# An opening norm moved into the attention, rows loaded before late weights, folding products spread, maxima in halves

## What was changed

- The opening becomes two generators. The decayed sum stays in `ffn0`; its last norm, `norm_opened`, runs in the attention after it, two steps behind each of the first softmax shifts.
- In the first block SyncE issues the second block's rows and context before the late weights, instead of behind them.
- `last_routing`: the products of a bias with the second weights are cut into pieces of 1, 1, 2 and 4 experts and set between other work of TensorE; the first column sums and the turn of the normed context come before the wait for `combT`.
- `experts1`: the first two groups of rows are loaded before the first experts' weights, and before the wait for the normed context. At the end of `experts1`, the combining of block 0 takes six steps instead of three behind group 7, and at group 8 the squares of group 9 and the rest of the combining come before group 8's first moments.
- Perceiver: the maximum over 128x1024 scores becomes two maxima over 128x512, and the exponentials of each half wait for their own.

```diff
             link(dve.tensor_tensor(x, x_in, part, ALU.add))
             yield
-            yield from layer_norm(dve, link, [(x, xn_next, t) for t in range(TILES)], by_pool=True)
+
+        def norm_opened(dve, link, i):
+
+            x = xa(i)
+            for n, _ in enumerate(layer_norm(dve, link, [(x, xn_next, t) for t in range(TILES)], by_pool=True)):
+                yield
+                if n == 2:
+                    yield
             dve.sem_inc(flow_a.opened, 1)
...
                 def _(sp):
-                    if i == 0:
-                        load_later_weights(sp)
                     sp.wait_ge(flow_a.opened, due(flow_a.opened, 1))
                     if more:
                         load_rows(sp, i + 1)
                     sp.wait_ge(context_a.turned, due(context_a.turned, 1))
                     if more:
                         load_context(sp, context_a, i + 1)
+                        if i == 0:
+                            load_later_weights(sp)
...
-                        if more and s == 19:
-                            give_root(pool, 4)
...
                         if s == 19:
-                            some(opening, 5)
-                        if s == 20:
                             run(opening)
...
-                    def bias_products(half):
-
-                        for e in range(4 * half, 4 * half + 4):
+                    def bias_products(first, last):
+
+                        for e in range(first, last):
...
-                        m.then_inc(products, 1)
+                        return m
...
                     wait_for(pe, prev.all_used)
+                    pe.wait_ge(weights_loaded, 16 * WEIGHTS)
+                    bias_products(0, 1)
                     routing.turn(pe)
                     context_c.turn(pe, banks[3])
+                    bias_products(1, 2)
                     routing.logits(pe)
                     context_c.keys(pe, banks[3])
-                    bias_products(0)
+                    bias_products(2, 4).then_inc(products, 1)
                     routing.rank(pe)
-                    bias_products(1)
+                    bias_products(4, 8).then_inc(products, 1)
                     for half in range(2):
                         later_values(pe, half)
+                    column_sums(0)
                     routing.turn_comb(pe)
+                    turn_normed_context(pe)
                     pe.wait_ge(routing.combT_ready, routing.value())
                     routing.bias(pe)
-                    column_sums(0)
-                    turn_normed_context(pe)
                     pe.wait_ge(bias_taken, 1)
                     column_sums(1)
...
                     sp.wait_ge(experts_known, 1)
-                    sp.wait_ge(context_c.taken, ahead(context_c.taken, 2))
-                    sp.wait_ge(kv2.kx_ready, ahead(kv2.kx_ready, TILES))
                     for g, tiles in enumerate(GROUPS):
...
+                        if g == 0:
+                            sp.wait_ge(kv2.kx_ready, ahead(kv2.kx_ready, TILES))
+                            for sem in scattered:
+                                sp.wait_ge(sem, 64 * BLOCKS)
+                            load_rows(0)
+                            load_rows(1)
+                            sp.wait_ge(context_c.taken, ahead(context_c.taken, 2))
                         for n in tiles:
...
-                            if n == 2:
-                                for sem in scattered:
-                                    sp.wait_ge(sem, 64 * BLOCKS)
-                                load_rows(0)
-                                load_rows(1)
...
-                        if g == LAST - 1:
-                            give_root(pool, 4)
                         pool.wait_ge(second_variance, since_routing(second_variance, g + 1))
                         pool.tensor_tensor(r2[:, 0:n], v2[:, 0:n], minus_half[:, 0:n], ALU.pow).then_inc(second_root, 1)
+                        if g == LAST - 2:
+                            give_root(pool, 4)
...
                     def rest_of(g, numbers):
                         first_scale(g, numbers)
-                        if g == LAST - 1:
-                            some(combining, 3)
                         second_moments(g)
-                        if g == LAST - 1:
-                            run(combining)
                         times_gain(g, numbers)
                         if g == LAST - 2:
-                            some(combining, 3)
+                            some(combining, 6)
...
                         numbers = expert_numbers(mybir.EngineType.DVE, g)
+                        if g == LAST - 1:
+                            add_squares(g + 1)
+                            run(combining)
                         first_moments(g)
-                        if g + 1 <= LAST:
+                        if g + 1 < LAST:
                             add_squares(g + 1)
...
-                        act.wait_ge(mx_ready, due(mx_ready, b + 1))
                         for j in range(2):
+                            act.wait_ge(mx_ready, due(mx_ready, 2 * b + j + 1))
...
-                        dve.wait_ge(scores_taken, due(scores_taken, 2 * b + 2))
-                        dve.tensor_reduce(negmax[b % 2], s3, AX, ALU.max, negate=True).then_inc(mx_ready, 1)
+                        for j in range(2):
+                            dve.wait_ge(scores_taken, due(scores_taken, 2 * b + j + 1))
+                            dve.tensor_reduce(negmax[b % 2][:, 4 * j:4 * j + 4], s3[:, 4 * j:4 * j + 4, :], AX, ALU.max,
+                                              negate=True).then_inc(mx_ready, 1)
...
                 opening = open_rows(dve, link, 0, banks[2])
                 run(opening)
+                run(norm_opened(dve, link, 0))
...
             prev = attention("attends", "attention", flow_a, prev, 1, norm_pairs(flow_a, xa(i)), k_x1, kv1, [],
                              scaled[:, 0:1], None, add_gated(xa(i), lambda t: tg[:, 1:2]), into=(xa(i), bo1),
-                             rows=last_rows)
+                             rows=last_rows,
+                             pool_first=None if i + 1 == BLOCKS else lambda pool: give_root(pool, 4),
+                             dve_first=None if i + 1 == BLOCKS else lambda dve, link, n=i + 1: norm_opened(dve, link, n))
```

More of the change, by code:

```diff
@@ L1380, in _ @@
                 def _(pe):
-                    def bias_products(half):
-                        for e in range(4 * half, 4 * half + 4):
+                    def bias_products(first, last):
+                        for e in range(first, last):
                             for c in range(4):
-                                m = pe.matmul(product_banks[half][:, (e % 4) * D:(e % 4 + 1) * D],
+                                m = pe.matmul(product_banks[e // 4][:, (e % 4) * D:(e % 4 + 1) * D],
                                               k_f1["be1"][:, e * 4 + c:e * 4 + c + 1].to_broadcast([P, P]),
                                               w2[:, c, e, :], start=(c == 0), stop=(c == 3))
-                        m.then_inc(products, 1)
+                        return m
                     def column_sums(half):
@@ L2358, in perceiver @@
                   "k_done:16 k_sq:16 k_summed:8 k_rooted:8 k_normed:16 k_turned:16 kT_ready:16 v_done:16 v_ready:16 "
-                  "scored:8 scores_taken:16 mx_ready:8 p_ready:16 p_turned:16 pT_ready:16 mixed:16 o_ready:16 "
+                  "scored:8 scores_taken:16 mx_ready:16 p_ready:16 p_turned:16 pT_ready:16 mixed:16 o_ready:16 "
                   "o_turned:8 oT_ready:8 done:4 taken:4", body)
```

## What the kernel has to compute

```python
x = x + tanh(g_xattn[0]) * _L0_xattn_ref(_layernorm(x), ctx, ctx)      # decayed sum over time
x = x + tanh(g_ffn[0])   * _L0_ffn_ref(_layernorm(x), ...)             # 16 experts, top 2, and a shared one
x = x + tanh(g_xattn[1]) * _L1_xattn_ref(_layernorm(x), ctx, ...)      # 16 heads of 8
x = x + tanh(g_ffn[1])   * _L1_ffn_ref(_layernorm(x), ...)             # 8 experts, top 2, layer norms inside
x = x + tanh(g_xattn[2]) * _L2_xattn_ref(_layernorm(x), ctx, ctx, mask, ...)
x = x + tanh(g_ffn[2])   * _L2_ffn_ref(_layernorm(x), ...)             # 4 experts with low-rank parts, top 2
x = x + tanh(g_xattn[3]) * _L3_xattn_ref(ctx, _layernorm(x), mask, ...)  # perceiver, 16 heads of 64
x = x + tanh(g_ffn[3])   * _L3_ffn_ref(_layernorm(x), ...)             # attention, then 8 experts
```

## Where the time went without the edit

| | before |
|---|---|
| median of three executions | 1331.86 us (1327.18 to 1332.08) |
| profiled execution | 1333.66 us |
| span in its profile | 1331.9 us |
| TensorE matmul busy | 1149.9 us (86%) |
| VectorE busy | 939.6 us (71%) |
| ScalarE busy | 703.0 us (53%) |
| GpSimd busy | 345.5 us (26%) |

### Profiler output for the unedited kernel

One profiled execution on the slowest core, in us unless ns is written; L12 is line 12 of the kernel. 1 busy time (PEld: TensorE's weight loads), 2 busy tenths in 40 slices (PEclk: granted clock), 3 DMA queues, 4 the chain that ended last, 5 costly groups with the idle time before them and its releaser, 6 DMA issues.

```text
span 1331.9 us, 27129 instructions
## 1 busy us (share of the span) xinstructions
PE 1149.9 (86%) x10081; PEld 778.2 (58%) x10081; DVE 939.6 (71%) x2784; ACT 703.0 (53%) x1505; POOL 345.5 (26%) x301
## 2 busy tenths in 40 slices
PE   6779788897888978898899899799989889989887
PEld 4546465464688935466565467565456656546655
DVE  4376676857636777786868777768787686877684
ACT  2444444454566625765545576444577445567542
POOL 2304215041201510552200352310154310045100
PEclk9889899899889979999999999999999999999999
DMA  6500000010145500000000000100000100000000
GB/s 215 218 9 17 17 1 25 2 49 5 46 131 151 152 23 1 1 2 11 19 1 1 1 2 2 36 1 1 1 1 2 32 5 9 2 1 1 2 2 9
DMA packets 35874, 40.09 MB, mean 30 GB/s; under 512 B 4881, under 2 KB 27673, under 8 KB 35357
## 3 DMA queue, kind: packets, MB, share of 16 engines
q1 hardware_dynamic: 33696, 34.15, 8.4%
q0 software_dynamic: 2048, 4.21, 1.2%
HBM read 30.07 MB, written 8.28 MB: 29 GB/s over the span
## 4 chain that ended last, share of the span: by engine, by line
PE 47%; DVE 27%; issue 10%; ACT 5%; POOL 4%; DMA 3%; SPq 2%; DVEq 0%; POOLq 0%; ACTq 0%
PE bank L2002 5%; PE bank L2007 4%; PE bank L1794 4%; DVE work L668 3%; DVE small L667 3%; DVE small L674 3%; PE bank L2426 3%; PE bank L2411 2%; PE bank L1995 2%; PE bank L517 2%; PE bank L2038 2%; PE bank L525 2%; DVE small L2262 2%; PE bank L1130 2%; PE bank L1586 2%
## 5 line engine op out<-in xcount | busy, mean ns | idle before, releaser
L301 POOL TENSOR_TENSOR root<-variance,minus_half 128x2 f32<-128x2 f32 (+1 forms) x68 | 54.2, 798 | 606.1 <-DVE variance L318 347.0
L2177 ACT ACTIVATE work<-work,small 128x128 f32<-128x128 f32 x256 | 78.3, 388 | 84.8 <-DVE small L2304 84.8
L2235 POOL TENSOR_TENSOR small<-small 128x16 f32<-128x16 f32 x32 | 93.0, 2905 | 108.0 <-DVE small L2263 106.5
L2262 DVE TENSOR_REDUCE small<-work 128x16 f32<-128x1024 f32 x48 | 58.4, 1217 | 43.8 <-ACT work L2141 42.2
L2007 PEld LDWEIGHTS bank<-consts,work 128*128 128x128 f32 x576 | 64.5, 141 | 29.7 <-issue 17.4
L633 ACT ACTIVATE work<-work 128x512 f32<-128x512 f32 x96 | 59.9, 630 | 40.9 <-DVE work L668 40.4
L2007 PE MATMUL bank<-consts,work 128*128 128x128 f32 x576 | 75.1, 275 | 5.2 <-DVE work L2276 2.3
L667 DVE TENSOR_REDUCE small<-bank 128x8 f32<-128x512 f32 x96 | 65.6, 684 | 19.5 <-PE bank L525 17.7
L2002 PE MATMUL bank<-w_x,cxT 128*128 128x512 f32 x128 | 63.5, 619 | 17.4 <-DVE work L2276 17.4
L391 ACT COPY xnT<-bank 128x256 f32<-128x256 f32 x48 | 17.4, 370 | 111.6 <-PE bank L386 111.6
L1154 PEld LDWEIGHTS bank<-w_l,work 128*128 128x128 f32 x352 | 51.9, 195 | 41.2 <-ACT work L1217 25.8
(11 more groups left out here) (342 smaller groups left out, 2886.4 us busy)
## 6 DMA issues: line engine op xcount, KB each, us to landing
work<-in_up_dram SPq DMA_DIRECT2D x39, 258.0 KB, 2.9
y<-work SPq DMA_DIRECT2D x9, 258.0 KB, 4.2
q_more<-x_sorted SPq DMA_DIRECT2D x9, 256.0 KB, 4.3
w_f<-in_f_dram SPq DMA_DIRECT2D x1, 2180.0 KB
w_x<-in_x_dram SPq DMA_DIRECT2D x1, 2115.0 KB
w_l<-in_l_dram SPq DMA_DIRECT2D x1, 2088.5 KB, 10.3
work<-in_ctx_dram SPq DMA_DIRECT2D x8, 256.0 KB, 3.3
w_f1d<-in_f1d_dram SPq DMA_DIRECT2D x4, 512.0 KB
```

The source lines that it names most:

```text
L2177: ins = act.activation(s_sb[b % 2][:, c * P:(c + 1) * P], s_sb[b % 2][:, c * P:(c + 1) * P], ACT.Exp, bias=negmax[b % 2][:, c:c + 1])
L2235: pool.tensor_tensor(k_rs, k_ssq, half_power, ALU.pow).then_inc(k_rooted, 1)
L2262: link(dve.tensor_reduce(dst, sq.rearrange("p (h d) -> p h d", d=XD), AX, ALU.add))
```

## Forecast, written ahead of the run

Only places where the end hangs on what is moved were priced: 4.2 + 4 + 4.5 - 2 + 0.3 = 11 us off 1331.9, so 1321 us. Range 1314 to 1328 us in 8 of 10 cases.

## On the chip

Faster: a run takes 1.7% less time than it did.

| | before | after |
|---|---|---|
| median of the runs | 1329.52 us (1325.59 to 1332.08, 4 runs) | 1309.05 us (1308.08 to 1310.17, 4 runs) |
| ratio | 1 | 0.983, 95% interval 0.9803 to 0.9857 |
| span of the profiled execution | 1331.9 us | 1306.9 us |
| mean granted TensorE clock in it | 0.965 | 0.973 |

A forecast was written before the change was run, and what follows sets the result against it.

The forecast's parts named there:

- the maxima: Perceiver: first exponentials start 0.6 us earlier, counting only at each perceiver's last step; extra instruction costs VectorE something; net 0.3 us off.
- The opening's norm: Opening's last norm: TensorE's 2.56 us wait goes three times, scaling costs 1.2 us back in the attention; 4 us off.
- The second block's rows: First `ffn0`: VectorE's 4.12 us wait for these rows behind the late weights goes, once; 4.2 us off.
- The last routing: Sums before the `combT` wait, a quarter of first products in idle time, rows before weights: 4.5 us off.
- The end of the expert stage: End of `experts1`: group 9's squares no longer cover GpSimd's first root of group 8; 2 us charged.

## Review

### Why the prediction was right in its direction and wrong in its size

The forecast was 1321 us, 11 us off, 1314 to 1328; 1309.05 us was measured, 20.5 us off. The main cause of the outcome is that waits went at three places where the end hangs on them, and that with each of these waits some of TensorE's matmuls at its lower clock went or became rarer. These are the opening, whose two parts alone brought the kernel from 1330.4 to 1315.6 us; the perceiver's maxima in halves, which alone brought it to 1318.6 us; and the last routing, with 1323.5 us alone. In the traces the three are worth 9.8, 8.9 and 5.9 us, and the end of the expert stage takes 1.8 back, which makes 22.8. For the maxima the prediction had allowed 0.3 us: of the 11.8 us by which the stretches exceed its sum, 8.6 are there.

**The step that failed: the maxima.** The prediction said that the earlier first exponentials count only at the last step of each perceiver and that the extra instruction costs VectorE something: 0.3 us off in all. With the halves alone the kernel took 1318.63 us, a ratio of 0.9915 (0.9887 to 0.9943). With the halves, but every exponential waiting for both, it took 1326.86 us (0.997). So the earlier start is the main cause, and the step was wrong in three ways.

- VectorE pays nothing. Two maxima took 1.27 us where one took 1.22, yet the first of them starts 1.20 us behind the first addition (541.67 to 542.87 after), where the one maximum started 1.32 us behind it (557.16 to 558.48 before). From the first addition to the key scaling VectorE needed 4.67 us instead of 4.73 (541.67 to 546.34, 557.16 to 561.89). The Trainium skill's page "VectorE: DVE Perf Modes" says in its section "The DRAIN you can't avoid" that the next operation starts only after the pipeline has emptied, and in its section "Rules for kernel authors" that the number of operations should be kept low. By that rule the split costs time; the measurement decides against it here.
- ScalarE is on the chain in one step more. In the step that also places the last tile of queries, the exponentials, that placing, a copy, the squares and the taking of the keys run one behind the other on ScalarE before TensorE can score again. ScalarE's timeline of that step, first before, then after:

```profile
599.75 2.45 ACT L2177 ACTIVATE work<-work,small 128x128 f32<-128x128 f32 x8 [2.84 <-DVE small L2304]
602.10 1.24 ACT L2163 ACTIVATE qT<-bank,scaled 128x512 f32<-128x512 f32 x2
603.24 0.57 ACT L2192 COPY work<-bank 128x512 f32<-128x512 f32 x1
603.71 1.08 ACT L2141 ACTIVATE work<-bank 128x512 f32<-128x512 f32 x2
604.68 1.07 ACT L2171 COPY work<-bank 128x512 f32<-128x512 f32 x2
```

```profile
583.47 2.45 ACT L2182 ACTIVATE work<-work,small 128x128 f32<-128x128 f32 x8 [2.18 <-DVE small L2310]
585.82 1.24 ACT L2168 ACTIVATE qT<-bank,scaled 128x512 f32<-128x512 f32 x2
```

No idle time stands between these lines; only the first one waits, 2.84 us before and 2.18 after. The step became shorter by that much, 9.15 us instead of 9.80, in every perceiver. With the halves and all exponentials waiting for both maxima it took 9.73, so that 0.6 us of it belong to the earlier start.

- The end of the perceiver keeps its clock more often. There the chain runs from the maximum over the exponentials, a turn, a mix and a division to the last projection, and TensorE waits at each. TensorE's timeline of one end, first before, then with the halves alone:

```profile
1044.31 0.60 PE L2007 MATMUL bank<-consts,work 128*128 128x128 f32 x4
1045.35 0.66 PE L2007 MATMUL bank<-consts,work 128*128 128x128 f32 x4 [0.43 <-ACT work L2177]
1046.30 1.17 PE L2065 MATMUL bank<-work 128*64 128x65 f32 x32 [0.29 <-ACT work L2186]
1048.61 0.66 PE L2072 MATMUL bank<-consts,work 128*128 128x128 f32 x4 [1.14 <-DVE work L2312]
1049.94 3.46 PE L2081 MATMUL bank<-w_x,work 128*128 128x128 f32 x16 [0.67 <-ACT work L2192]
```

```profile
1029.52 1.10 PE L2007 MATMUL bank<-consts,work 128*128 128x128 f32 x8
1030.91 1.17 PE L2065 MATMUL bank<-work 128*64 128x65 f32 x32 [0.29 <-ACT work L2186]
1033.22 0.66 PE L2072 MATMUL bank<-consts,work 128*128 128x128 f32 x4 [1.14 <-DVE work L2314]
1034.55 2.05 PE L2081 MATMUL bank<-w_x,work 128*128 128x128 f32 x16 [0.67 <-ACT work L2192]
```

The wait of 0.43 us inside the turn is gone, and the projection's 16 instructions take 2.05 us instead of 3.46, at a granted clock of 1.00 instead of 0.56. Ends at a clock of 1.00 are 17.1 us long with the halves and 17.7 to 17.8 without. Without the earlier exponentials 5 of 20 ends were that short and the others took 18.7 to 19.4 us, at a clock of 0.91; with them 8 of 12 kept the clock of 1.00. That the shorter stall keeps the clock is read from these counts, which are small; no run changed the clock alone.

Of the 8.9 us for four perceivers some 1.0 belong to VectorE's shorter steps, 2.4 to the step in which ScalarE is on the chain (0.6 each) and 2.4 to the ends at the same clock (0.6 each). The remaining 3 us are clock, some 2 of them in the ends. About 1 looks like chance: two of the four traces without halves have one step of 11.4 us where the others have 9.4 to 9.7.

**The opening's norm: right in its steps, with a term left out.** The prediction took off the 2.56 us that TensorE waited, and put 1.2 us back for VectorE in the attention. The payment is there: the stretch to the fourth block's attention, whose `ffn0` had no such norm to lose while the attention ahead of it got one, became 1.4 us longer. Rows first and norm together were priced at 8.2 us; the traces of the three kernels that have both show 9.8 (7.1 and 4.1 off, 1.4 back), of which 5.0 belong to the norm, priced at 4; and the two parts alone timed 14.5 us off (10 to 19). What was left out is the clock. After its wait TensorE ran a part of the attention at the lower of its two levels, 1.2 and 2.4 GHz: in the first 8 us the granted clock was 0.57 to 0.79 before, and is 1.00 after. The scores' eight instructions took 1.99 us there and now take 1.09 (start us, us; first before, then after):

```profile
157.71 1.99 PE L525 MATMUL bank<-work 64*64 64x512 f32 x8
```

```profile
147.76 1.09 PE L525 MATMUL bank<-work 64*64 64x512 f32 x8
```

The Trainium skill's page "TensorE: Matmul & The Clock Gate", section "Part 1: The HAM clock gate (the "warmup" mystery)", says that "the default state is throttled, and activity releases the throttle"; the trace agrees, with these two clocks.

**The second block's rows: right in the wait, with the clock left out here too.** 4.2 us were taken off for the wait behind the late weights. SyncE issued the rows at 33.21 us before and at 18.22 after, and no wait is left. Alone this part brought 5.7 us (ratio 0.9957, 0.9937 to 0.9977). That the price came so near is in part luck: VectorE's wait was 4.1, 1.8, 2.4 and 2.6 us in four traces that had it, and the forecast read the longest. What fills the gap is the clock. Behind the wait TensorE's next 30 matmuls took 8.24 us at a granted clock of 0.74; with the rows first they took 6.19 us at 1.00. GpSimd's wait for the context behind the same weights (6.8 us) held the next step as well.

**The last routing: right in mechanism, a little small.** 4.5 us were taken off; from its first turn to the experts' first turn the stretch went from 36.7 to 30.8 us on the mean of eight traces, 5.9 us. Alone the part brought 8.2 us (5 to 12). One reason was not foreseen, and it is the clock again: the column sums, once the wait ahead of them was gone, took 3.71 us at a clock of 1.00 in all three traces with the part, and 5.2 to 6.4 us at 0.58 to 0.71 in the other five. The whole change lost half of that again: four later matmuls of the stretch took 2.77 us instead of 1.98, and the granted clock of the whole stretch was 0.83 where it had been 0.82. The folding, the sums and the row loads were not timed one by one.

**The end of the expert stage: right.** 2 us were charged for GpSimd's root that nothing covers any more; the stretch became 1.8 us longer, and without this part the kernel took 1306.1 us instead of 1309.05. The wait for that root grew by 0.8 us (0.49 to 1.31), and the one ahead of the last group's moments by 0.6 (0.73 to 1.34).

**What stays open.** The parts, timed alone, add up to 34 us (11.3, 14.5 and 8.2 by their ratios), the whole change with its costly end undone to 24.4 (ratio 0.9817). The intervals are 3 to 5 us wide to either side, and the expert stage swings by 6 us and more between traces; whether the parts share a gain was not tried. Part of the difference is clock that does not follow from the code of the stretch: up to the third attention the kernel with the opening's two parts alone took 220.7 us at a granted clock of 0.98, and the whole change, with the same code there, 226.0 us at 0.95. Why the clock differs between them is not known. The stretches of the traces add up to 22.8 us, which the measured ratio allows.

### What to carry to other kernels

A halved intermediate result is worth pricing by its consumer, not by its producer: look for each place where the consumer's engine is on the chain, also only once in eight steps, and at the end of the stage, where no other step covers the chain. A wait of TensorE can cost more than its own length where slow matmuls follow it, as the 30 that took 8.24 us behind a wait and 6.19 us without; read the granted clock of the stretch behind the wait and compare the same matmuls at both clocks before pricing the wait. Work of one engine that used to cover another engine's latency, as the squares did for the root, should not be moved ahead of the request.

### What the runs showed of the hardware

- The granted clock goes with the spread between runs of one kernel: in the 25 executions of the kernel before, times went from 1324.46 us at a mean clock of 0.971 to 1337.54 us at 0.961.
- The same eight instructions for column sums took 5.40 us behind waits, at a granted clock of 0.68, and 3.71 us without, at 1.00; the same sixteen of the last projection 3.46 us at 0.56 and 2.05 us at 1.00.
- A stage that loads weights as it goes, the experts, took between 86.5 and 92.8 us in five traces of kernels that are the same there, and 88.9 to 94.0 us in three with another order of its first loads.
